# Fixed rounds of two units replaced by one written-out list per engine, with the side branch detached

## The edit

The rounds, the slots and the shared banks A and F are gone. `UNITS` gives one order of the 16 units, and every engine has one list of steps written out for all of them, in which steps of three or four units alternate. Buffers of a unit rotate by three (large ones by two). In place of A and F there are four banks X0 to X3, and a table says for each step of each unit which bank it writes; waits for a bank stand written out in TensorE's list. The side pieces have list positions of their own: pieces 0 and 1 run in the first quarter, pieces 5, 6 and 7 in the last quarter of TensorE's list. Their output is no longer added by VectorE: `side_down` accumulates into the PSUM bank in which the FFN output of that sequence's layer 1 is summed, and `layer_out` takes both at once. `side_out` (VectorE, 8 times), `keep_xn` (ScalarE, 8 times) and the sum `ybx` (GpSimd, 8 times) are dropped, and `input_plus_bias` (GpSimd, 8 times) is new. The 16 scores matmuls of a unit are one step instead of four. The loads of `x` and of the rotation tables are split into more transfers.

```diff
-SLOTS = 2
-N = B * L // SLOTS
...
+UNITS = [(0, 0), (0, 1), (0, 2), (1, 0), (0, 3), (1, 1), (0, 4), (1, 2), (0, 5), (1, 3), (0, 6), (1, 4), (0, 7), (1, 5), (1, 6), (1, 7)]
+NU = len(UNITS)
+BUF = 3
+BIG = 2
+SIDE = 4
...
+X_TURN = [1, 0, 2, 1, 1, 1, 1, 0, 2, 1, 0, 1, 2, 0, 1, 2]
...
+FFN_OUT = [1, 2, 0, 1, 2, 2, 2, 3, 0, 1, 3, 1, 1, 3, 1, 2]
+FFN_IN = [[1, 0, 3, 3, 2, 0, 3, 1, 0, 0, 0, 0, 3, 0, 3, 3], [3, 3, 3, 1, 0, 1, 1, 1, 1, 2, 1, 0, 0, 2, 3, 0]]
+S_TURN = [2, 1, 0, 1, 0, 2, 1, 1]
+SIDE_IN = [[0, 2, 3, 2, 2, 2, 0, 1], [3, 0, 3, 3, 3, 1, 1, 0], [1, 2, 3, 2, 2, 0, 2, 2]]
+SIDE_W = [2, 3, 0]
 LN1W, LN1B, LN2W, LN2B, GNW, GNB, B1 = 0, L, 2 * L, 3 * L, 4 * L, 5 * L, 6 * L
...
+        def waiter(eng):
+            seen = {}
+            def need(s, value):
+                if value > seen.get(id(s), 0):
+                    seen[id(s)] = value
                     eng.wait_ge(s, value)
-            else:
-                eng.wait_ge(s, value)
...
-        SIDE_BANK = [1, 0, 0]
...
-            def keep_xn(j):
-                passed(act, ln_done[0], j)
-                nc.scalar.activation(tiles_of(lin[0], j), xn[:, :, :], ACT.Copy).then_inc(xn_kept, 1)
...
+            def side_silu(j, k):
+                need(gu_done, NS * j + k + 1)
+                need(sh_ready, NS * (j - 2) + k + 1)
+                nc.scalar.activation(sg[j % 2][:, k, :], X[SIDE_IN[k][j]][:, 0:S], ACT.Silu).then_inc(sg_ready, 1)
...
+            def input_plus_bias(j):
+                need(ln_done[0], j + 1)
+                need(ld_b2[1], 16)
+                nc.gpsimd.tensor_tensor(rows_of(xall, j), rows_of(xall, j),
+                                        b2[1][:, :].unsqueeze(1).broadcast_to([P, T, D]), ALU.add).then_inc(xb_ready, 1)
...
+            def residual_plus_bias(u):
+                s, j = UNITS[u]
+                need(yres_ready, u + 1)
+                need(layer_ready, u - BUF + 1)
+                if s == 0:
+                    need(ld_b2[0], 16)
+                    added = b2[0][:, :].unsqueeze(1).broadcast_to([P, T, D])
+                else:
+                    need(xb_ready, j + 1)
+                    added = rows_of(xall, j)
+                nc.gpsimd.tensor_tensor(yb[u % BUF][:, :, :], yres[u % BUF][:, :, :], added, ALU.add).then_inc(yb_ready, 1)
...
-            def side_out(j):
-                passed(dve, down_done, j)
-                nc.vector.tensor_tensor(tiles_of(xall, j), F[0][:, 0:S].rearrange("p (t d) -> p t d", t=T),
-                                        tiles_of(xall, j), ALU.add).then_inc(side_ready, 1)
...
+            def layer_out(u):
+                s, j = UNITS[u]
+                need(ffn2_done, u + 1)
+                if s == L - 1:
+                    need(down_done, j + 1)
+                need(yb_ready, u + 1)
+                nc.vector.tensor_tensor(rows_of([lin[1], xall][s], j),
+                                        X[FFN_OUT[u]][:, 0:S].rearrange("p (t d) -> p t d", t=T),
+                                        yb[u % BUF][:, :, :], ALU.add).then_inc(layer_ready, 1)
...
-            def project(p, n):
-                s, _ = unit(p, n)
-                passed(pe, xT_ready[p], n)
-                for t in range(T):
-                    bank_free(pe, (masked[1 - p][t], n if p else n - 1))
-                    m = mm(SC[:, 2 * p + t, 0:3 * D], xT[p][:, t * P:(t + 1) * P],
-                           wqkv[s][:, :, :, :].rearrange("p c h k -> p (c h k)"), start=True, stop=True)
-                m.then_inc(qkv_done[p], 1)
-                bank_free(pe, (yres_ready[p], n - 1))
-                mm(A[p][:, 0:S], wg[s][:, :], xT[p][:, :], start=True, stop=True).then_inc(g_done[p], 1)
...
+            def project(u, t):
+                s, _ = UNITS[u]
+                need(xT_ready, u + 1)
+                need(ld_qkv[s], 48)
+                need(wv_ready, s + 1)
+                m = mm(SC[:, 2 * (u % 2) + t, 0:3 * D], xT[u % BUF][:, t * P:(t + 1) * P],
+                       wqkv[s][:, :, :, :].rearrange("p c h k -> p (c h k)"), start=True, stop=True)
+                if t == T - 1:
+                    m.then_inc(qkv_done, 1)
+            def project_gate(u):
+                s, _ = UNITS[u]
+                need(xT_ready, u + 1)
+                need(ld_wg[s], 16)
+                mm(X[GATE[u]][:, 0:S], wg[s][:, :], xT[u % BUF][:, :], start=True, stop=True).then_inc(g_done, 1)
...
+            def ffn_out(u, k, first=False):
+                s, _ = UNITS[u]
+                need(h_ready, 2 * u + k + 1)
+                need(ld_w2[s], 16)
+                for t in range(T):
+                    for f in (2 * k, 2 * k + 1):
+                        m = mm(X[FFN_OUT[u]][:, t * P:(t + 1) * P], hT[u % BUF][:, f, t * P:(t + 1) * P], w2[s][:, f, :],
+                               start=first and (t, f) == (0, 2 * k), stop=False, skip_group_check=True)
+                if k == 1:
+                    m.then_inc(ffn2_done, 1)
...
-            def side_down(t, j):
-                for k in range(NS):
-                    passed(pe, sh_ready[k], j)
-                for k in range(NS):
-                    m = mm(F[0][:, t * P:(t + 1) * P], sh[:, k, t * P:(t + 1) * P], sw[2][:, k, :],
-                           start=(k == 0), stop=(k == NS - 1))
-                if t == T - 1:
-                    m.then_inc(down_done, 1)
...
+            def side_in(j, k):
+                need(snT_ready, j + 1)
+                need(sw_ready, 2)
+                b = X[SIDE_IN[k][j]]
+                mm(b[:, 0:S], sw[0][:, k, :], snT[j % 2][:, :], start=True, stop=True)
+                mm(b[:, S:2 * S], sw[1][:, k, :], snT[j % 2][:, :], start=True, stop=True).then_inc(gu_done, 1)
+            def side_down(j, first=False):
+                need(sh_ready, NS * (j + 1))
+                need(sw_ready, 3)
+                b = X[FFN_OUT[unit_of(1, j)]]
                 for t in range(T):
-                    for k in range(2):
-                        ffn_out(1, t, k, n)
-            pe.wait_ge(ld_msk, 16)
...
-            def iteration(i):
-                first = isinstance(i, int) and i == 0
-                j = side_of(i)
-                if isinstance(i, int) and i == 1:
-                    for s in range(L):
-                        pe.wait_ge(ld_w1[s], 16)
-                        pe.wait_ge(ld_w2[s], 16)
-                    pe.wait_ge(ld_wo[1], 16)
-                if on(i - 1):
-                    project_out(0, i - 1)
-                if on(j) and not first:
-                    side_in(0, j)
-                if on(i):
-                    project(0, i)
-                if first:
-                    pe.wait_ge(sw_ready, 1)
-                    side_in(0, j)
-                if on(j):
-                    side_in(1, j)
-                if on(i - 1):
-                    attend(1, i - 1)
-                if on(j) and not first:
-                    bank_free(pe, (sh_ready[1], j))
-                    side_in(2, j)
...
+            pe.wait_ge(layer_ready, 6)
+            attend(8)
+            pe.wait_ge(h_ready, 13)
+            project_out(7)
+            pe.wait_ge(ys_ready, 8)
+            qk_turn(9)
+            pe.wait_ge(h_ready, 14)
+            variance(8)
+            pe.wait_ge(yT_ready, 9)
+            ffn_out(6, 0, first=True)
+            ffn_out(6, 1)
+            pe.wait_ge(masked, 27)
+            pe.wait_ge(scores_copied, 9)
+            pe.wait_ge(v_ready, 10)
+            scores(9)
+            pe.wait_ge(qkT_ready, 10)
+            x_turn(10)
+            pe.wait_ge(layer_ready, 7)
+            state(9)
+            pe.wait_ge(yres_ready, 8)
+            side_in(2, 1)
+            pe.wait_ge(xT_ready, 11)
+            rstd_spread(8)
+            pe.wait_ge(gvar_ready, 9)
+            side_turn(3)
+            pe.wait_ge(masked, 28)
+            project(10, 0)
+            pe.wait_ge(masked, 29)
+            project(10, 1)
+            pe.wait_ge(snT_ready, 4)
...
+            side_turn(7)
+            pe.wait_ge(sh_ready, 21)
+            ffn_in(13, 1)
+            pe.wait_ge(snT_ready, 8)
+            side_in(7, 0)
+            pe.wait_ge(ys_ready, 15)
+            project_out(14)
+            pe.wait_ge(h_ready, 27)
+            side_in(7, 1)
+            pe.wait_ge(yres_ready, 15)
+            attend(15)
+            pe.wait_ge(h_ready, 28)
+            side_in(7, 2)
+            pe.wait_ge(sh_ready, 22)
+            variance(15)
+            pe.wait_ge(sh_ready, 23)
+            y_turn(14)
+            pe.wait_ge(yT_ready, 16)
+            ffn_out(13, 0, first=True)
+            side_down(5)
+            ffn_out(13, 1)
+            pe.wait_ge(y2T_ready, 15)
+            rstd_spread(15)
+            pe.wait_ge(layer_ready, 14)
+            ffn_in(14, 0)
+            pe.wait_ge(ys_ready, 16)
+            project_out(15)
+            pe.wait_ge(gvar_ready, 16)
+            side_down(6, first=True)
+            pe.wait_ge(h_ready, 29)
+            ffn_in(14, 1)
```

(331 more changed lines are left out.)

1920 lines of the change are left out of this document (1171 added, 749 removed).

## What the kernel has to compute

```python
x = L0_attn_X                                # (8, 256, 128)
xn = _layernorm(x, axis=-1)
x = x + _L0_attn_ref(xn, ...) + _L0_ffn_ref(xn, w_gate, w_up, w_down)

# _L0_attn_ref: 2 layers, 8 heads of 16, FFN 512
Xn = _layernorm(X, ln1_w[i], ln1_b[i])
Q, K, V = Xn @ WQ[i], Xn @ WK[i], Xn @ WV[i]  # per head
Q = Q * cosq + _rotate_every_two(Q) * sinq
K = K * cosk + _rotate_every_two(K) * sink
scores = jnp.einsum('bhsk,bhtk->bhst', Q, K) * Dm[None]
Y = jnp.einsum('bhst,bhtk->bhsk', scores, V)
Y = _groupnorm(Y, gn_w[i], gn_b[i])
G = jax.nn.silu(Xn @ WG[i])
Y = G * Y @ WO[i] + X
Yn = _layernorm(Y, ln2_w[i], ln2_b[i])
X = jax.nn.silu(Yn @ ffn_w1[i] + ffn_b1[i]) @ ffn_w2[i] + ffn_b2[i] + Y

# _L0_ffn_ref: hidden 384, int weights times 1/127
h = jax.nn.silu(xn @ wg.T) * (xn @ wu.T)
side = h @ wd.T
```

## Baseline

| engine | busy us | share of the span | instructions |
|---|---|---|---|
| TensorE, matmuls (PE) | 231.8 | 86% | 2074 |
| TensorE, weight loads (PEld) | 182.0 | 67% | 2074 |
| VectorE (DVE) | 173.5 | 64% | 493 |
| GpSimd (POOL) | 144.1 | 53% | 163 |
| ScalarE (ACT) | 107.8 | 40% | 282 |

### One profiled run, no edit

How to read it: one execution, slowest core, us unless ns; L and a number is a source line. 1 busy time by engine, 2 the same in 40 slices (tenths; PEclk the granted TensorE clock), 3 DMA queues, 4 the chain that set the end, 5 groups by cost and what they waited for, 6 DMA issues and landing times.

```text
span 269.7 us, 5798 instructions
## 1 busy us (share of the span) xinstructions
PE 231.8 (86%) x2074; PEld 182.0 (67%) x2074; DVE 173.5 (64%) x493; ACT 107.8 (40%) x282; POOL 144.1 (53%) x163
## 2 busy tenths in 40 slices
PE   0668979959999899999999899989998976885845
PEld 0545757847877787868787778777776755565734
DVE  3365568486495859594959496859676857744420
ACT  2114424613445354625462537262716251351211
POOL 5232534634557575757484747474736665384330
PEclk9979999979999999999999999999999999899777
DMA  8960000000000000000000000000000000000000
GB/s 173 273 179 0 2 1 2 1 0 2 2 2 2 0 2 19 2 2 2 19 2 0 2 21 2 0 4 19 1 4 2 19 0 2 0 2 19 1 22 21
DMA packets 13221, 5.64 MB, mean 21 GB/s; under 512 B 6660, under 2 KB 12696, under 8 KB 13192
## 3 DMA queue, kind: packets, MB, share of 16 engines
q1 hardware_dynamic: 7952, 3.62, 5.3%
q10 hardware_dynamic: 5080, 1.18, 2.3%
q0 software_dynamic: 160, 0.46, 0.6%
HBM read 4.21 MB, written 1.05 MB: 19 GB/s over the span
## 4 chain that ended last, share of the span: by engine, by line
PE 50%; DVE 17%; issue 14%; POOL 12%; DMA 4%; ACTq 2%; ACT 1%; POOLq 0%; DVEq 0%
PE F L994 8%; PE F L1003 8%; PE SC L941 7%; POOL grs L527 5%; DVE nrm L620 5%; DMA xall<-in_L_attn_X 4%; PE F L1017 3%; PE F L1018 3%; PE SC L912 3%; DVE sc L679 2%; DVE rsin L663 2%; PE A L923 2%; PE A L957 2%; DVE rcos L657 2%; PE F L903 2%
## 5 line engine op out<-in xcount | busy, mean ns | idle before, releaser
L527 POOL TENSOR_TENSOR grs<-gve,half 128x16 f32<-128x16 f32 x16 | 46.5, 2907 | 13.9 <-DVE gve L686 13.9
L545 POOL TENSOR_TENSOR sc<-scraw,msk 128x512 f32<-128x512 f32 x16 | 20.4, 1273 | 34.2 <-ACT scraw L379 34.2
L1003 PE MATMUL F<-w,hT 128*128 128x128 f32 x256 | 36.2, 283 | 0.5 <-ACT hT L407 0.3
L994 PE MATMUL F<-y2T,w 128*128 128x256 f32 x128 | 35.2, 422 | 1.3 <-ACT y2T L397 1.3
L513 POOL TENSOR_TENSOR ve<-mv,eps 128x2 f32<-128x2 f32 x40 | 8.0, 199 | 51.2 <-DVE mv L614 51.2
L1003 PEld LDWEIGHTS F<-w,hT 128*128 128x128 f32 x256 | 32.6, 197 | 1.7 <-ACT hT L407 0.9
L679 DVE TENSOR_TENSOR sc<-SC,msk 128x512 f32<-128x512 f32 x48 | 31.3, 684 | 3.2 <-PE SC L941 2.4
L941 PE MATMUL SC<-qT,kT 32*128 32x128 f32 x512 | 30.8, 317 | 0.0
L516 POOL TENSOR_TENSOR rs<-ve,half 128x2 f32<-128x2 f32 x40 | 28.7, 718 | 3.2 <-POOL ve L513 0.2
L407 ACT ACTIVATE hT<-F,vcol 128x256 f32<-128x256 f32 x64 | 26.9, 473 | 6.5 <-PE F L994 6.2
L994 PEld LDWEIGHTS F<-y2T,w 128*128 128x128 f32 x128 | 25.2, 207 | 5.4 <-ACT y2T L397 1.8
(11 more groups left out here) (81 smaller groups left out, 429.4 us busy)
## 6 DMA issues: line engine op xcount, KB each, us to landing
w<-in_L_attn_ffn_w SPq DMA_DIRECT2D x4, 256.0 KB, 5.3
out<-xall SPq DMA_DIRECT2D x8, 128.0 KB, 1.8
xall<-in_L_attn_X ACTq DMA_DIRECT2D x1, 896.0 KB, 9.8
rot<-in_rotation SPq DMA_DIRECT2D x1, 512.0 KB, 6.1
msk<-in_masks SPq DMA_DIRECT2D x1, 197.0 KB, 3.2
qint<-in_L_ffn_w_gate POOLq DMA_DIRECT2D x1, 192.0 KB, 4.5
qint<-in_L_ffn_w_up POOLq DMA_DIRECT2D x1, 192.0 KB, 4.4
qint<-in_L_ffn_w_down SPq DMA_DIRECT2D x1, 192.0 KB, 4.3
```

What stands on the lines that cost most here:

```text
L527: nc.gpsimd.tensor_tensor(grs[p][:, :], gve[p][:, :], half[:, :], ALU.pow).then_inc(grstd_ready[p], 1)
L994: m = mm(F[FFN_BANK[k]][:, r * S:(r + 1) * S], w1[s][:, f * P:(f + 1) * P], y2T[p][:, :], start=True, stop=True)
L1003: m = mm(F[1][:, t * P:(t + 1) * P], hT[p][:, f, t * P:(t + 1) * P], w2[s][:, f, :], start=(f == 0), stop=(f == NF - 1))
```

## Forecast, written ahead of the run

The prediction took TensorE to bound the kernel, in the middle almost by throughput. From 270.8 us it took 8 (end), 2 (clock) and 3 (start) and added 3 (middle waits): 260.8, rounded to 260 us, range 250 to 271.

## On the chip

The kernel after takes 228.4 us, the median of 4 runs (228.29 to 229.09), against 271.13 us before. The kernel before was measured again beside the experiments: 269.71 us beside the first four, 270.79 us beside the last three.

What follows compares the result with a forecast made beforehand.

Steps and rivals of the forecast that it cites:

- 8 us from filled gaps at the end: Tail: three late side pieces, 17 us of independent work, fill 15 us of TensorE idle time; 8 us won.
- 2 us from the clock there: End: 35 us of busy time stand at granted clock 0.91 and 0.82; 2 us won.
- 3 us at the start: Start: two units and side work side by side win 3 of the 8 us idle after the first inputs.
- TensorE bounds the kernel, in the middle almost by throughput, so a better order has nearly nothing to win there: Middle, 140 to 180 us: matmuls busy 38.61 of 40 us at full clock, all kept, so order wins nearly nothing.
- longer score steps put waits into the middle, 3 us: Middle: three units on hand-placed banks, some held long, and longer score steps add waits; 3 us charged.
- The filler at the end: Tail: detached side pieces, three late in the list, fill TensorE's idle time; 8 us won.
- the 17 us that the prediction added up from busy times: End: three late side pieces at 5.7 us each, counted as independent work against 15 us of idle.
- The strongest way to the other side: Middle: waits for banks and VectorE cut TensorE's busy share 97% to 90%, 12 us; 274 us; slower had 0.14.

Runs made afterwards that it cites:

- the first four: Before with scores whole 266.89 us; after with scores cut 273.6 us; before without side pieces 5 to 7 268.64 us; after without them 226.65 us.
- the last three: After with scores whole but late 267.86 us; after without side pieces 2 to 4 228.2 us; before with scores whole and without pieces 5 to 7 267.94 us.

## Afterwards

### Why the prediction was wrong

**The direction was right, the places were not.** The prediction said faster, by 8 us from filled gaps at the end, 2 us from the clock there and 3 us at the start. ScalarE copies one bank of each unit's scores, so the starts of these 16 copies mark the progress. At the start far more was won than 3 us: the first copy starts 3.0 us earlier, the fourth 16.7 us earlier (57.0 instead of 73.7 us); the second unit's copy now comes 3.2 us behind the first instead of 16.5. At the end nothing was won: from the fourteenth copy to the end the kernel before takes 56.3 us and the kernel after 56.0. TensorE is busy 51.3 us of this stretch instead of 40.0, and its granted clock there is 1.00 instead of 0.88, but neither made the stretch shorter.

**The step that failed: "TensorE bounds the kernel, in the middle almost by throughput, so a better order has nearly nothing to win there".** It was read from 38.61 busy of 40 us. The middle gave 26.2 of the 43.2 us of span: from the fourth to the fourteenth copy the distance between two units fell from 14.0 to 11.4 us, at full clock in both kernels, so the clock is not the cause there. Busy time was no proof of a bound. Without three side pieces and with whole scores, the kernel before has 23 us less busy TensorE, and takes 267.9 instead of 270.8 us. So the 26.3 us by which TensorE's busy time fell with the change (231.8 to 205.5 us, the same 2074 matmuls) do not explain the 43 us either. The kernel after without three side pieces of its middle takes 228.2 instead of 228.4 us, though TensorE was 97% busy in that stretch. In both kernels much of TensorE's work is filler in the gaps of a chain that runs over several engines, and the filler makes the row look full.

The Trainium skill, Perfetto Trace Analysis, "Identifying the Most-Contended Engine", says that matmul busy share is no good measure of how close TensorE is to its limit, and points to the compute rate reached and the busy share of the weight loads instead. In this case's trace the two shares do lie apart: between 140 and 180 us of the kernel before, weight loads were busy 30.68 of 40 us, 77%, where matmuls were busy 97%. But the weight loads' share doesn't show the limit either: from 95 to 180 us of the kernel after it is 82%, and three side pieces less there saved 0.2 us.

**The main cause of the measured outcome is the order of the steps: it shortened the chain of dependent steps from unit to unit, and the place of the scores is the one link of it that was tried.** The scores of a unit write all four SC banks. The projections of later units write into the same banks, so they wait until VectorE and ScalarE have read the scores out. Before, the scores were four steps with others between: from 110.87 to about 115.6 us, 4.7 us, against 1.10 us whole. Then a projection followed, then its rotation on VectorE, GpSimd's addition, a transpose and ScalarE's copies, and only then the next scores: one such way for every unit. The new lists put the scores in one step and, in places, two projections and then two scores behind each other (the scores at 72.60 and 76.70 us). Putting the whole scores only one to three steps later in TensorE's list, behind about 1.7 us of other steps on average (an estimate from the timeline, 27 us over 16 units), raised the time from 228.4 to 267.9 us. That is 39 of the 43 us, with no extra matmul. TensorE's idle time rose by 28.4 us and its busy time by 10.6 us. A lower clock makes the matmuls longer, so what it cost in that run (0.968 on average, 0.87 between 20 and 60 us, against 1.00) is at most about these 10.6 us, an estimate. Cutting them in pieces at the same places as well gives 273.6 us, the time before and a little more. The kernel with late scores keeps everything else of the change, the dropped additions, the buffers, the four banks, the split loads and the place of the side pieces, and is 3 us faster than the kernel before: with the scores late, all of these together bring no more.

What this doesn't show: that the scores are a special step. No other step was moved by as much, and in a list in which every step waits for the one before it, another might cost as much.

**Neither half does it alone.** Old rounds with cut scores take 269.7 us and with whole scores 266.9; new lists with cut scores take 273.6 (measured beside these two) and with whole scores 228.4 (beside 271.1 for the kernel before). In the old rounds the chain moves to VectorE and GpSimd once the scores are whole: TensorE's share of the chain that ended last falls from 50 to 29%, that of the two others together rises from 29 to 46%. In the kernel after TensorE has 71% of that chain, and still three side pieces less in its middle save 0.2 us: a share of the chain is no proof of a bound either. In the old rounds one step of VectorE often stood in that chain behind an addition of GpSimd (last section).

**The term "longer score steps put waits into the middle, 3 us" had the wrong sign.** The cuts were the cost: a quarter of the scores takes 0.43 us from its start to the next step, four of them 1.72 us, whole 1.10 us. That is 10 us of TensorE's time for 16 units, and the group fell from 30.8 to 18.8 us busy. By itself, in the old rounds, this was worth 3 to 4 us.

**The filler at the end.** That the late side pieces fill idle time was right, though they are less work than the 17 us that the prediction added up from busy times, which overlap: taking them out made TensorE's busy time 10.1 us shorter in the kernel before and 8.7 us in the kernel after. Without pieces 5 to 7 the kernel after takes 226.65 us, and TensorE's idle time between 180 and 226 us rises from 3.6 to 12.2 us. But in the kernel before the same pieces were nearly free too: without them it takes 268.6 instead of 269.7 us. So these pieces cost a microsecond or two in either kernel, and moving them can't have won 8: with or without them the last copy of scores starts at 202.2 or 200.7 us and the end comes 24 to 25 us later. The term was sized by the idle time to be filled, and filling idle time shortened nothing here. No run detached the side branch alone.

**The strongest way to the other side**, waits for banks in the middle that make the kernel 274 us, is near what the kernel after shows when its scores are cut again (273.6 us). The lists are as fragile as feared, only not as they stood in the change.

**What stays open.** How the 43 us divide between the three sets of buffers, the bank tables and the order of VectorE's and GpSimd's lists was not tried, nor what the faster start, with the second unit right behind the first, was worth by itself. The lists with late or cut scores were not ordered anew around them, so 273.6 us is the cost of cutting these lists, not the best that lists with cut scores could do.

### What to carry to other kernels

A row of matmul busy time near 97% doesn't prove that TensorE sets the pace: take 10 us of its work away, and if the time stays, look for the chain. A step that holds banks for which the next unit waits is the first to try earlier and in one piece, with filler before or behind it, not in it; here this paid 3 to 4 us in the old lists and 45 us in the new ones. A fixed order of steps holds as a whole: one step moved behind about 1.7 us of others in each of 16 units cost 39 us.

### What the runs showed of the hardware

Alternating small and large matmul steps costs time that no wait shows. Eight scores matmuls (32 rows each, in four row groups) between steps of 128 rows take 0.43 us to the next step; 32 in a row take 1.10 us, 0.28 us for eight. It went both ways: the group fell from 30.8 to 18.8 us busy when the old rounds got whole scores, and rose from 18.8 to 31.3 us when the new lists got cut ones.

A step of VectorE can be stretched by one of GpSimd. In the kernel before, the second layernorm's scaling stands right behind the rotation, just when GpSimd adds the rotated parts (timeline, VectorE and GpSimd):

```profile
147.71 1.55 DVE L620 TENSOR_SCALAR nrm<-yres,mv,rs 128x128 f32<-128x128 f32 x2
147.86 1.32 POOL L522 TENSOR_TENSOR qk<-rcos,rsin 128x512 f32<-128x512 f32 x1 [0.26 <-DVE rsin L663]
149.41 0.41 PE L986 MATMUL F<-msk,nrm 128*128 128x128 f32 x2 [0.69 <-DVE nrm L620]
```

Of two scalings, one took 1.29 us instead of 0.33, and TensorE idled 0.69 us for it. It was so in all 12 units that pass between 60 and 220 us: the two scalings of each take 1.28 to 1.55 us together. The rows of this step in the two kernels (min/median/max ns), before and after:

```profile
L620 DVE TENSOR_SCALAR nrm<-yres,mv,rs x32: 333/509/1294, 46.5 to 257.9; 128x128 f32<-128x128 f32 x32
```

```profile
L732 DVE TENSOR_SCALAR nrm<-yres,mv,rs x32: 317/344/1303, 37.5 to 217.3; 128x128 f32<-128x128 f32 x32
```

The new order mostly avoids the meeting; the group fell from 22.3 to 14.0 us busy. The Trainium skill has the mechanism in SBUF — State Buffer, "SBUF: two separate sides": VectorE and GpSimd share a pair of ports under an exclusive lock; when VectorE's instruction is of a kind that needs the pair too, the one that comes second waits for the whole instruction of the other. The trace fits this: the scaling ends at 149.26 us, right behind GpSimd's addition, which ends at 149.18. What it is worth in the 43 us was not measured.
